# A recommendation tower: late selections over 128 rows, the last chunk's last fields in two parts, new orders, and zero products in another place

## The chip, the cores and the metric

The kernel runs on one core of one Trainium2 chip. The metric is the device time of one execution in microseconds (us). An execution that was also profiled gives the span (from the first to the last instruction), the rows of each engine and the clock that TensorE (PE) was granted.

## The reference, cut to what matters

There are 2048 samples with 39 integer ids each, one for each field. Every field has its own table with 64 numbers a row. The tables have 1000, 1250, 12,500 or 125,000 rows.

```
e[b, f, :] = tbl_f[ids[b, f]]              # 39 fields, 64 numbers each
s = sum(e, axis=-1)                        # one number for a field and sample
z = s[:, ROW] * s[:, COL]                  # all 741 pairs of different fields
h = concat([z, dense_ctx], axis=1)         # 741 + 16 columns
h = maximum(h @ W_top1 + b_top1, 0)        # 757 x 512
h = maximum(h @ W_top2 + b_top2, 0)        # 512 x 256
y = h @ W_top3                             # 256 x 1
```

So only the sum of each table row is needed. The kernel sums whole small tables and looks the sums up; from the large tables it gathers rows and sums them. Everything is float32.

## The kernel before, in words

**Fields and chunks.** The samples form four chunks of 512, each of four tiles of 128. The 28 fields with small tables are "early". The other 11 are "late": nine of them are called a, the last two b. The late fields' rows are gathered from DRAM by GpSimd (`fetch`, line 412), 128 rows at a time; for one, three, four and five a-fields of chunks 0 to 3 the sum is looked up from summed "middle" tables instead.

**Early fields.** An id is split into a shelf (which of 128 partitions) and a slot. SyncE loads tables into four stages. `sum_group` (line 1075) sums them on PE and `split_groups` splits the sums into three bf16 parts. For chunk 0 the shelves are spread over the partitions by PE (`spread`). They are also saved to DRAM (`save_shelves`, line 302), and for chunks 1 to 3 each group of four fields is loaded back broadcast (`load_shelves`, line 322). `onehots` (line 475, VectorE) compares them with the partition number. `lookup` (line 1104, PE) multiplies a one-hot by the table parts: four products with 32 output columns each. ScalarE copies the result, `pick` masks it by the slot, and `sum_lanes` (line 1157) sums the lanes into the bank `early`, which ScalarE copies to `s_early`: three bf16 parts of 28 numbers for each sample.

**Late fields.** `sum_a` and `sum_b` on VectorE sum the gathered rows, `split_a` and `split_b` split them into three parts, PE transposes these (`transpose_a`, line 1181, and `transpose_b`, line 1189), and ScalarE copies them to rows 0 to 26 and 32 to 40 of `s_late`. Row 27 holds ones.

**Pairs.** The 741 pairs and the dense columns are six blocks k of up to 128 rows. In `select_first` (line 1209) and `select_second` (line 1225) PE multiplies `s_early` or `s_late` by a matrix of zeros and ones (in `bc`), which puts the first and the second factor of each pair into a bank. Blocks 0 to 2 take both from `s_early`; the second factors of 3 to 5 and a part of the first of 5 come from `s_late`. These selections of late fields read 27, 28 or 41 rows. ScalarE copies the first factor out, VectorE multiplies (`multiply`, line 551), ScalarE rounds the product (`round_z`) and VectorE takes the remainder (`remainder`).

**Layers.** `layer1(c, k, m)` (line 1261) is three products of 128 x 128 by 128 x 512: high weights with high z, low weights with high z, high weights with low z. There are 24 such calls a chunk. `layer2` (line 1285) does the same for h, eight calls a chunk, and `y` the last layer. `relu1` and `remainder_h` stand between.

**The orders.** Every engine works through its own list, written out by hand at the end of each block: SyncE's transfers from line 351, VectorE's steps from line 619, ScalarE's from line 923 and PE's from line 1319. Semaphores connect them. An engine waits in place, so a step whose input is late holds all that stands behind it. SyncE waits for free stages and for the shelves' save in the same way. `keep(m, n)` (line 1068) issues n products with a zero matrix into bank `ph[m]`; the kernel has 13 of them, eight late in chunk 0 and five in chunk 1.

## Time and profile before

| | us |
|---|---|
| median of 3 runs | 191.74 |
| lowest, highest | 191.49, 193.58 |
| profiled execution | 191.66 |
| its span | 189.9 |
| PE busy (share of the span) | 163.4 (86%) |
| VectorE (DVE) busy | 141.4 (75%) |
| ScalarE (ACT) busy | 123.2 (65%) |
| GpSimd (POOL) busy | 128.6 (68%) |
| mean granted clock of PE | 0.973 of full |
| moved by DMA | 47.03 MB |

The profiled execution lies 1.76 us above its span. A busy time is what an engine's instructions took together. It doesn't say which engine sets the end: that is read from the chain of waits, from the rows in order of time and from what stands behind each idle stretch in square brackets. "L1240" is line 1240 of the kernel. A PE row gives rows x columns of the weights, then the moving operand. PE's products are pipelined, so one product's length (0.39 us) says less than the distance from its start to the next one's start.

### The profile page before, as it was taken

To read this page: it belongs to the slowest core of one execution; us is meant where nothing else is said; L and a number is where in the kernel's file an instruction comes from. 1 tells how busy PE (TensorE), PEld (TensorE's weight loads), DVE (VectorE), ACT (ScalarE), POOL (GpSimd) and SP (SyncE) were. 2 spreads that over 40 slices of the span, in tenths; PEclk is the share of its full clock that TensorE was granted. 3 is DMA by queue.
4 is the path that set the end of the run, shared out by engine and by line. 5 is a ranking of instruction groups with operands and counts; after the bars stand their busy time and mean duration, and the time that the engine had idled before them with its cause. 6 is when DMAs were issued, how large, how long until landed. Compare 5 with 4: busy or idle time off the path is not lost. (4 is left out here: it accounts for less than half of the span.)

```text
span 189.9 us, 3254 instructions
## 1 busy us (share of the span) xinstructions
PE 163.4 (86%) x975; PEld 95.1 (50%) x975; DVE 141.4 (75%) x323; ACT 123.2 (65%) x474; POOL 128.6 (68%) x130
## 2 busy tenths in 40 slices
PE   0877896579979678898889799999999999999994
PEld 0111242225734244666445347776565686765881
DVE  1514236999995599999996989999899987836430
ACT  2795897879958636976624489948767663325413
POOL 6877877877778778777788787778887778720000
PEclk9999999955999999999999999999999999999999
DMA  6999999998999999999999759999811111100000
GB/s 180 344 406 400 403 394 389 381 400 292 328 319 253 242 378 393 398 381 330 208 368 387 290 133 232 383 397 391 319 26 29 29 27 31 28 14 0 3 0 0
DMA packets 14145, 47.03 MB, mean 248 GB/s; under 512 B 3628, under 2 KB 4780, under 8 KB 11312
## 3 DMA queue, kind: packets, MB, share of 16 engines
q1 hardware_dynamic: 9480, 42.47, 63.2%
q0 software_dynamic: 3968, 4.07, 8.3%
q10 hardware_dynamic: 680, 0.28, 0.6%
q8 instruction: 8, 0.13, 0.3%
q14 instruction: 9, 0.07, 0.1%
HBM read 46.56 MB, written 0.25 MB: 247 GB/s over the span
## 5 line engine op out<-in xcount | busy, mean ns | idle before, releaser
L414 POOL DMA_INDIRECT rows<-tab,idc x124 | 127.1, 1025 | 38.5 <-issue 37.5
L1276 PE MATMUL ph<-z_hi,w_hi 128*128 128x512 f32 (+2 forms) x96 | 44.6, 465 | 0.2 <-ACT h L909 0.2
L1280 PE MATMUL ph<-z_lo,w_hi 128*128 128x512 f32 (+2 forms) x96 | 38.8, 405 | 0.6 <-DVE z_lo L567 0.6
L890 ACT ACTIVATE stage<-stage 128x64 f32<-128x64 f32 x160 | 38.5, 246 | 0.7 <-DMA stage<-shelves 0.7
L1277 PE MATMUL ph<-z_hi,w_lo 128*128 128x512 f32 (+2 forms) x96 | 38.4, 400 | 0.0
L890 ACT ACTIVATION_READ_ACCUMULATOR stage<-stage 128x1 f32 x160 | 30.6, 191 | 0.0
L481 DVE TENSOR_SCALAR shelf_b<-shelf_b,fc 128x2048 bf16<-128x2048 bf16 x28 | 21.3, 774 | 9.7 <-DMA shelf_b<-shelf_scratch 5.7
L857 ACT CAST z_hi<-z 128x512 fp32r<-128x512 f32 (+2 forms) x24 | 14.9, 620 | 16.0 <-DVE z L561 14.9
L1276 PEld LDWEIGHTS ph<-z_hi,w_hi 128*128 128x128 f32 (+2 forms) x96 | 18.5, 193 | 10.4 <-issue 6.7
L468 DVE TENSOR_REDUCE msum<-stage 128x32 f32<-128x2048 f32 (+1 forms) x10 | 23.4, 2343 | 0.3 <-DMA stage<-shelves 0.3
L1280 PEld LDWEIGHTS ph<-z_lo,w_hi 128*128 128x128 f32 (+2 forms) x96 | 18.4, 192 | 5.9 <-DVE z_lo L567 1.8
L1277 PEld LDWEIGHTS ph<-z_hi,w_lo 128*128 128x128 f32 (+2 forms) x96 | 18.7, 195 | 2.3
L567 DVE TENSOR_TENSOR z_lo<-z,z_hi 128x512 fp32r<-128x512 f32 (+2 forms) x24 | 16.4, 685 | 1.4 <-ACT z_hi L857 1.4
L800 ACT CAST shelf_b<-ph 128x512 bf16<-128x512 f32 x28 | 14.3, 619 | 4.5 <-PE ph L1247 4.5
L835 ACT CAST picked<-look 128x512 bf16<-128x512 f32 x21 | 12.2, 581 | 7.7 <-PE look L1117 7.3
L1247 PE MATMUL ph<-ids_h,bc 128*128 128x512 bf16 x28 | 10.3, 453 | 6.6 <-DVE ids_h L438 5.4
L513 DVE SCALAR_TENSOR_TENSOR mid_picked<-bc,mid_slot,look 128x98 f32<-128x98 bf16 x52 | 13.4, 311 | 0.8 <-PE look L1176 0.7
L1117 PE MATMUL look<-shelf_b,tparts 128*32 128x512 bf16 x84 | 9.0, 409 | 5.5 <-DVE shelf_b L481 2.6
L1301 PE MATMUL ph<-h,w_hi 128*128 128x512 f32 x32 | 12.9, 404 | 0.5 <-DVE h L616 0.5
L901 ACT ACTIVATE h<-ph 128x512 fp32r<-128x512 f32 x16 | 9.3, 598 | 5.2 <-PE ph L1280 4.7
L1303 PE MATMUL ph<-h,w_hi 128*128 128x512 f32 x32 | 12.6, 395 | 0.0
L1302 PE MATMUL ph<-h,w_lo 128*128 128x512 f32 x32 | 12.6, 395 | 0.0
(105 smaller groups left out, 219.8 us busy)
## 6 DMA issues: line engine op xcount, KB each, us to landing
shelf_b<-shelf_scratch SPq DMA_DIRECT2D x22, 512.0 KB, 11.3
stage<-shelves SPq DMA_DIRECT2D x10, 1024.0 KB, 9.1
stage<-shelves SPq DMA_DIRECT2D x5, 1088.0 KB, 15.8
stage<-group SPq DMA_DIRECT2D x5, 1024.0 KB, 9.3
slot_b<-slot_scratch SPq DMA_DIRECT2D x12, 224.0 KB, 10.3
stage<-group SPq DMA_DIRECT2D x2, 1280.0 KB
rows<-tab,idc POOLq DMA_INDIRECT x124, 5.7
w_raw<-w SPq DMA_DIRECT2D x6, 256.0 KB, 9.4
```

The source lines that it names most:

```text
L414: pool.indirect_dma_start(rows[:, n % ROW_RING, k, :], None, late_tables[k], bass.IndirectOffsetOnAxis(ap=idc[:, at:at + 1], axis=0)).then ...
L468: dve.tensor_reduce(o, stage[:, use % STAGES, 0:n * DIM].rearrange("p (r d) -> p r d", d=DIM), AX.X, ALU.add).then_inc(stage_free[use % ST ...
L481: dve.tensor_scalar(onehot[:, a:b, :], shelf_b[:, a:b, :], fc[:, C_PART:C_PART + 1], None, ALU.is_equal).then_inc(onehot_ready, 1)
L513: dve.scalar_tensor_tensor(out=mid_picked[:, t * WMID:(t + 1) * WMID], in0=slots, scalar=mid_slot[:, s:s + 1], in1=look[:, t * WMID:(t + 1 ...
L567: dve.tensor_tensor(z_lo[0:n, k % ZRING, cs], z[0:n, k % 2, cs], z_hi[0:n, k % ZRING, cs].bitcast(F32), ALU.subtract).then_inc(z_lo_ready, 1)
L800: act.copy(shelf_b[:, f, :], SPREAD_BANKS[f % 3][:, :]).then_inc(shelf_copied, 1)
L857: act.copy(z_hi[0:n, k % ZRING, cs], z[0:n, k % 2, cs]).then_inc(z_hi_ready, 1)
L890: s = act.activation(row, row, ACT.Copy, accum_out=msum[:, i % 2, a + r:a + r + 1])
L1276: pe.matmul(ph[m][:, cs], hi, z_hi[0:n, k % ZRING, cs], start=(k == 0), stop=False)
L1277: pe.matmul(ph[m][:, cs], lo, z_hi[0:n, k % ZRING, cs], start=False, stop=False)
L1280: mm = pe.matmul(ph[m][:, cs], hi, z_lo[0:n, k % ZRING, cs], start=False, stop=(k == KCH - 1 and half != 0))
L1301: pe.matmul(bank[:, cs], hi, h1_hi[:, k, cs], start=(k == 0), stop=False)
```

## The change

- `s_late` gets 128 partitions (64 before). All of them are set to one at the start. The selections of late fields read 128 rows of it and of the selection matrix, whose other rows are zero.
- In the last chunk the b-fields of tiles 0 to 2 and of tile 3 are summed, split, transposed, copied, selected, multiplied and rounded as two parts. Their gathers count on two semaphores.
- The orders of SyncE, VectorE, ScalarE and PE are new. GpSimd's order is the same.
- The 13 zero products are gone. Eight others stand in chunk 0: three ahead of `turn_sums(1)`, two ahead of the first selection and one behind each of the next three.
- Unused code for halves of a chunk is gone from the layers.

The diff, cut to what the text speaks of (the orders' other moves are of the same kind):

```diff
-HALVES = False
+PART_TILES = [0, TILES - 1, TILES]
+LAST_PARTS = len(PART_TILES) - 1
...
-        s_late = sb("s_late", [2 * LANE, CHUNK], BF16)
+        s_late = sb("s_late", [P, CHUNK], BF16)
...
             load_w1(0)
-            load_group(0)
+            for n in range(6):
+                load_group(n)
             load_select()
-            load_group(1)
-            load_w1(1)
-            for n in range(2, 5):
-                load_group(n)
+            load_group(6)
+            for n in range(3):
+                load_piece(0, n)
             save_shelves()
-            for n in range(5, 7):
-                load_group(n)
-            load_w1(2)
-            load_piece(0, 0)
-            load_shelves(1, 0)
-            load_piece(0, 1)
+            for n in range(1, 4):
+                load_w1(n)
             load_mid_shelves(0)
-            for n in range(1, 3):
+            for n in range(2):
                 load_shelves(1, n)
-            load_piece(0, 2)
-            load_w1(3)
-            for n in range(2):
-                load_piece(1, n)
-            load_w1(4)
+            load_piece(1, 0)
+            load_shelves(1, 2)
+            load_piece(1, 1)
+            for n in range(4, 6):
+                load_w1(n)
             load_shelves(1, 3)
             save_slots()
-            load_shelves(1, 4)
-            load_w1(5)
-            load_shelves(1, 5)
+            for n in range(4, 6):
+                load_shelves(1, n)
...
                     for k in range(NA, NL):
-                        fetch(c * TILES + t, k, b_rows_in[c + (HALVES and c == LAST and t >= TILES // 2)])
+                        fetch(c * TILES + t, k, b_rows_in[c + (c == LAST and t >= PART_TILES[1])])
...
             pick(0, 1)
-            sum_piece(0, 1)
-            for n in range(2):
-                multiply(0, n)
+            sum_piece(0, 2)
+            multiply(0, 0)
+            split_w1(1)
             mid_onehots(0)
             remainder(0, 0)
+            onehots(1, 0)
             for n in range(1, 3):
-                onehots(1, n)
-            multiply(0, 2)
-            remainder(0, 1)
+                multiply(0, n)
...
             onehots(2, 2)
-            sum_a(1, 2)
+            remainder(1, 2)
             pick_middle(1, 2)
             sum_a(1, 3)
             split_a(1)
-            remainder(1, 2)
-            for n in range(3, 5):
+            onehots(2, 3)
+            masks(2)
+            multiply(1, 3)
+            onehots(2, 4)
+            remainder(1, 3)
+            multiply(1, 4)
+            for n in range(5, 7):
                 onehots(2, n)
...
-            sum_b(3)
-            split_b(3)
+            sum_b(3, 0)
+            split_b(3, 0)
             remainder(3, 4)
-            multiply(3, 5)
-            remainder(3, 5)
+            sum_b(3, 1)
+            split_b(3, 1)
+            for n in range(2):
+                multiply(3, 5, n)
+            for n in range(2):
+                remainder(3, 5, n)
...
                 if k == 5:
-                    mm = pe.matmul(bank[0:n, :], bc[0:ONE_ROW + 1, O_L1:O_L1 + n], s_late[0:ONE_ROW + 1, :],
-                                   start=False, stop=True)
+                    mm = pe.matmul(bank[0:n, :], bc[:, O_L1:O_L1 + n], s_late[:, :], start=False, stop=True)
...
-                    o, h = O_L2 + (k - 3) * P, RL if k == 5 else RA
-                    mm = pe.matmul(bank[0:n, cs], bc[0:h, o:o + n], s_late[0:h, cs], start=True, stop=True)
+                    o = O_L2 + (k - 3) * P
+                    mm = pe.matmul(bank[0:n, cs], bc[:, o:o + n], s_late[:, cs], start=True, stop=True)
...
             sum_group(6)
-            lookup(0, 4)
+            keep(0, 3, alone=True)
             turn_sums(1)
-            sum_lanes(0, 0)
-            for n in range(5, 7):
+            for n in range(4, 7):
                 lookup(0, n)
-            lookup(1, 0)
-            sum_lanes(0, 1)
+            for n in range(2):
+                sum_lanes(0, n)
+            keep(0, 2, alone=True)
             select_first(0, 0)
+            select_second(0, 0)
+            keep(0, 1, alone=True)
+            select_second(0, 1)
+            keep(0, 1, alone=True)
+            select_second(0, 2)
+            keep(0, 1, alone=True)
...
-            lookup(1, 4)
-            layer1(0, 3, 3)
-            keep(3, 3)
-            lookup(1, 5)
-            keep(3, 5)
+            for n in range(4, 6):
+                lookup(1, n)
             transpose_b(0)
...
             lookup(2, 1)
-            keep(3, 2)
+            for n in range(2, 4):
+                layer1(1, 1, n)
             lookup_middle(1, 2)
-            keep(3, 3)
+            layer1(1, 2, 0)
             lookup(2, 2)
-            layer1(1, 1, 3)
             transpose_a(1)
...
-            layer1(3, 3, 2)
-            transpose_b(3)
-            layer1(3, 3, 3)
-            select_second(3, 5)
-            for n in range(4):
+            for n in range(2, 4):
+                layer1(3, 3, n)
+            transpose_b(3, 0)
+            layer1(3, 4, 0)
+            select_second(3, 5, 0)
+            transpose_b(3, 1)
+            layer1(3, 4, 1)
+            select_second(3, 5, 1)
+            for n in range(2, 4):
                 layer1(3, 4, n)
```

## Rows read from the trace of the kernel before

**Rows 1.** The page: busy tenths and granted clock in 40 slices

```profile
PE   0877896579979678898889799999999999999994
...
PEclk9999999955999999999999999999999999999999
```

**Rows 2.** Chain of waits, 95 to 98: start, length, what

```profile
95.85 0.48 DVE a_sum L521
...
97.46 0.38 PE early L1185 x4
```

**Rows 3.** VectorE in order: start, length, line, wait before it

```profile
63.74 0.99 DVE L481 TENSOR_SCALAR shelf_b<-shelf_b,fc 128x2048 bf16<-128x2048 bf16 x1 [4.09 <-DMA shelf_b<-shelf_scratch]
...
97.23 0.68 DVE L567 TENSOR_TENSOR z_lo<-z,z_hi 122x512 fp32r<-122x512 f32 x1
...
102.83 0.75 DVE L481 TENSOR_SCALAR shelf_b<-shelf_b,fc 128x2048 bf16<-128x2048 bf16 x1 [1.57 <-DMA shelf_b<-shelf_scratch]
```

**Rows 4.** TensorE in order of time around a selection with 128 rows

```profile
90.34 0.40 PE L1280 MATMUL ph<-z_lo,w_hi 128*128 128x512 f32 x1
90.58 0.38 PE L1237 MATMUL pa<-s_early,bc 128*122 128x512 bf16 x1
...
91.03 0.40 PE L1277 MATMUL ph<-z_hi,w_lo 128*128 128x512 f32 x1
```

**Rows 5.** TensorE in order of time around a selection with 41 rows

```profile
174.29 0.40 PE L1280 MATMUL ph<-z_lo,w_hi 128*128 128x512 f32 x1
174.62 0.39 PE L1240 MATMUL pb<-s_late,bc 41*128 41x512 bf16 x1
...
175.27 0.39 PE L1277 MATMUL ph<-z_hi,w_lo 124*128 124x512 f32 x1
```

**Rows 6.** TensorE, a lookup of chunk 2 and the wait before it

```profile
107.27 0.40 PE L1117 MATMUL look<-shelf_b,tparts 128*32 128x512 bf16 x4 [1.14 <-issue]
```

**Rows 7.** TensorE, second transposition of the last chunk and its successor

```profile
173.40 0.39 PE L1196 MATMUL early<-bc,b_parts 128*9 128x128 bf16 x4
173.72 0.50 PE L1276 MATMUL ph<-z_hi,w_hi 128*128 128x512 f32 x1
```

**Rows 8.** GpSimd, the last gather; landing of line 414 gathers, 155 to 175

```profile
166.72 0.94 POOL L414 DMA_INDIRECT rows<-tab,idc  x1 [0.30 <-issue]
DMA to landing us min/median/max: 2.4/2.5/3.6
```

**Rows 9.** VectorE, last two fields: their sum, last split step

```profile
171.18 0.68 DVE L528 TENSOR_REDUCE b_sum<-rows 128x8 f32<-128x512 f32 x1
...
172.73 0.18 DVE L464 TENSOR_TENSOR b_parts<-b_rest,b_parts 128x12 bf16<-128x12 f32 x1
```

**Rows 10.** TensorE, first product of layer1(3,5,0), last of layer2(3)

```profile
177.79 0.40 PE L1276 MATMUL ph<-z_hi,w_hi 128*128 128x512 f32 x1
...
185.91 0.40 PE L1303 MATMUL ph<-h,w_hi 128*128 128x512 f32 x1
```

**Rows 11.** Stretches: length, busy PE, PEld, DVE, ACT, POOL, PEclk, DMA

```profile
35.00:38.00 3.00, 1.23 (x12) 0.37 (x12) 2.96 (x6) 3.00 (x21) 2.39 (x3) 0.87 1.01 369
42.00:47.30 5.30, 5.30 (x15) 3.10 (x15) 5.30 (x8) 5.18 (x36) 4.08 (x5) 0.50 0.86 312
61.80:67.70 5.90, 3.12 (x15) 1.12 (x16) 3.73 (x10) 3.12 (x18) 4.47 (x5) 1.00 1.04 267
97.20:165.00 67.80, 65.74 (x423) 43.01 (x423) 62.55 (x167) 44.41 (x180) 52.69 (x50) 1.00 0.61 202
```

**Rows 12.** ScalarE's and VectorE's first steps on h of chunk 0

```profile
74.31 1.30 ACT L901 ACTIVATE h<-ph 128x512 fp32r<-128x512 f32 x2 [1.44 <-PE ph L1280]
...
75.62 0.67 DVE L616 SCALAR_TENSOR_TENSOR h<-ph,h 128x512 fp32r<-128x512 f32 x1
```

**Rows 13.** Transfers: save of the shelves; landing of line 327 loads

```profile
shelf_scratch<-ids_h SPq DMA_DIRECT2D x1, 128.0 KB, 11.5
...
DMA to landing us min/median/max: 6.4/11.3/29.3
```

More of the change, by code:

```diff
@@ L541, in split_a, with split_b @@
                       a_parts_ready)
[L543 to L544 removed]
+            def split_b(c, part=None):
+                u, ts = c + (part or 0), tiles_of(part)
                 dve.wait_ge(b_paired, u + 1)
@@ L655, in _ @@
             multiply(0, 3)
+            split_w1(3)
+            remainder(0, 3)
             onehots(1, 3)
-            remainder(0, 3)
+            split_w1(4)
             multiply(0, 4)
-            onehots(1, 4)
-            split_w1(4)
-            onehots(1, 5)
+            for n in range(4, 6):
+                onehots(1, n)
+            remainder(0, 4)
             split_w1(5)
-            remainder(0, 4)
             sum_b(0)
@@ L752, in _ @@
             split_b(2)
-            pick(3, 1)
-            sum_piece(4, 1)
+            for n in range(2):
+                pick(3, n)
             multiply(2, 5)
@@ L762, in _ @@
             multiply(3, 0)
-            for n in range(2, 4):
-                remainder_h(2, n)
+            remainder_h(2, 2)
+            sum_a(3, 1)
+            remainder_h(2, 3)
+            sum_piece(4, 2)
             pick_middle(3, 2)
+            remainder(3, 0)
             split_middle(4)
-            sum_a(3, 0)
-            remainder(3, 0)
+            sum_a(3, 2)
             pick_middle(3, 3)
-            sum_a(3, 1)
-            multiply(3, 1)
-            for n in range(2, 4):
-                sum_a(3, n)
+            for n in range(1, 3):
+                multiply(3, n)
             remainder(3, 1)
             pick_middle(3, 4)
-            multiply(3, 2)
+            sum_a(3, 3)
             split_a(3)
@@ L1052, in _ @@
             place_factor(3, 5)
-            place_late_b(3)
-            round_z(3, 5)
+            for n in range(2):
+                place_late_b(3, n)
+            for n in range(2):
+                round_z(3, 5, n)
             for n in range(4):
@@ L1231, in select_second @@
                 if k == 5:
-                    pe.wait_ge(late_b_ready, c + 1 + (half or 0))
+                    pe.wait_ge(late_b_ready, c + 1 + (part or 0))
                 if at >= 2:
@@ L1259, in spread_slots, with layer1 @@
                 mm.then_inc(shelf_spread, 1)
-            def layer1(c, k, m, half=None):
-                n, cs = KROWS[k], columns_of(half)
-                done = c * KCH + k + 1 + (half or 0)
+            def layer1(c, k, m):
+                n = KROWS[k]
+                done = c * KCH + k + (LAST_PARTS if c == LAST and k == KCH - 1 else 1)
                 if m == 0:
@@ L1395, in _ @@
             select_first(1, 0)
-            lookup_middle(1, 0)
-            for n in range(2):
-                select_second(1, n)
             layer2(0, 0, 1)
+            select_second(1, 0)
             for n in range(2):
                 layer2(0, 1, n)
+            select_second(1, 1)
             for n in range(2):
@@ L1468, in _ @@
             select_second(2, 2)
-            for n in range(1, 3):
+            layer1(2, 0, 1)
+            lookup_middle(2, 3)
+            for n in range(2, 4):
                 layer1(2, 0, n)
-            lookup(3, 1)
-            layer1(2, 0, 3)
-            layer1(2, 1, 0)
-            lookup(3, 2)
-            for n in range(1, 4):
-                layer1(2, 1, n)
-            lookup(3, 3)
+            for n in range(2):
+                layer1(2, 1, n)
+            lookup(3, 0)
+            for n in range(2, 4):
+                layer1(2, 1, n)
+            lookup(3, 1)
             transpose_a(2)
@@ L1481, in _ @@
             select_second(2, 3)
+            lookup(3, 2)
+            select_first(2, 4)
             layer1(2, 2, 2)
-            select_first(2, 4)
+            lookup(3, 3)
             layer1(2, 2, 3)
+            layer1(2, 3, 0)
             lookup(3, 4)
             select_second(2, 4)
-            layer1(2, 3, 0)
+            layer1(2, 3, 1)
             lookup(3, 5)
-            for n in range(1, 3):
-                layer1(2, 3, n)
+            select_first(2, 5)
+            layer1(2, 3, 2)
             lookup(3, 6)
@@ L1520, in _ @@
             y(2)
-            select_second(3, 1)
+            for n in range(1, 3):
+                select_second(3, n)
             layer1(3, 0, 1)
             lookup_middle(3, 4)
-            layer1(3, 0, 2)
-            select_second(3, 2)
-            layer1(3, 0, 3)
+            for n in range(2, 4):
+                layer1(3, 0, n)
             for n in range(3):
```

472 lines of the change are left out of this document (219 added, 253 removed).

## The prediction

> **What bounds the kernel now.** I began with the page's slices [rows 1]. TensorE (PE) is 90% busy or more in nearly every slice of the second half, and its granted clock is full everywhere but in slices 9 and 10. So the second half is bound by PE, and something else bounds the first. The chain of waits says where the two meet [rows 2]: up to 97.2 us it runs over VectorE's sums and splits, from the transposition at 97.46 on it stays on PE but for short pieces. VectorE in order of time shows what stands ahead of that [rows 3]. At 63.74 it takes up the sixth group of one-hots of chunk 1, `onehots(1, 5)`, after 4.09 us of waiting for that group's shelves, and from there to the transposition it hardly stops. The kernel is thus three stretches: transfers until 63.7, VectorE until 97.2, PE until the end. Two resources follow close behind. In 97.2 to 165 VectorE is busy 62.55 of 67.80 us [rows 11], so it has 5.2 us in hand. GpSimd gathers one set of rows after the other without a wait; the last gather starts at 166.72 and its rows land 2.4 to 3.6 us later [rows 8]. VectorE sums those fields at 171.18 [rows 9], 0.9 to 2.1 us behind the landing. A faster PE meets these two next.
>
> **The change, part by part.** The span is 189.90 us and the profiled execution took 191.66, so 1.76 lie around the span; 191.66 is also within 0.1 of the median of the runs, 191.74. I sum from the span.
>
> *Selections over 128 rows.* A selection out of `s_late` with 41 rows [rows 5]: from the layer product ahead (174.29) to the second layer product behind (175.27) it is 0.98 us. The same sequence with a selection over 128 rows [rows 4] takes 90.34 to 91.03, 0.69 us, three products 0.23 apart. So a selection with few rows costs 0.29 us beyond its own columns, and the column counts do not change. There are four late selections a chunk (`select_first` 5, `select_second` 3 to 5). In chunk 0 they lie ahead of VectorE's wait at 63.74 and are worth nothing on the path; without that wait they would give 1.2. Of the twelve in chunks 1 to 3, eight stand between full products: 8 x 0.29 = 2.3 us. Four stand in the old order next to a lookup or a lane sum, whose products fill only 32 columns of the array, and share that transition: between 0 and 4 x 0.29, I take half, 0.6. Together 2.9 us, bounds 2.3 and 3.5. Could 128 rows cost something? Rows 4 show a selection that reads all 128 rows whose weights are loaded without a gap in the 0.23 us rhythm, so I take 0. The Trainium skill (TensorE: Matmul & The Clock Gate, Part 3) has it that a weight load overlaps running products only where its row group differs. By that rule each of the twelve would expose a load; the trace disagrees in these rows, and this is a rival below. The memset of `s_late` gets more partitions of the same width; GpSimd then waits for the gather indices anyway, so it costs nothing.
>
> *The last two fields in two parts (three tiles, then one).* Six more short steps on VectorE, hidden since VectorE is busy only about half the time after 165 [rows 1], and one more transposition on PE. From the transposition at 173.40 to its successor it is 0.32 [rows 7], with 0.1 more on that successor, so 0.4 us on the path; bounds 0.3 and 0.5. The two narrower selections have the columns of one. What the split buys is that only the last tile's gathers stand behind the last landing. That floor: rows land at 166.72 + 2.5 = 169.2 (to 170.3). Sum and split of all four tiles took 171.18 to 172.91, 1.73 us [rows 9]; a quarter of the 0.68 us sum saves 0.5, so 1.2. The transposition is at 170.4 to 171.5, then 0.3 + three layer products 0.8 + the small selection 0.1 + six products 1.4, and layer1(3,5,0) starts at 173.0 to 174.1. From there to the end of the span it was 189.90 - 177.79 = 12.1 us [rows 10]. The span can't be under 185.1 to 186.2.
>
> *PE's order up to `transpose_a(1)`.* The new order has one block of `layer1(1, 2, 0)` ahead of it that stood behind: three products, 0.7 us less remaining. The lookups and selections ahead are the same.
>
> *VectorE's order from `onehots(1, 5)` to `split_a(1)`.* Counting both lists, the steps are the same with `remainder(1, 2)` added, 0.68 us by its row at 97.23 [rows 3]. +0.6, since such steps overlap a little; bounds 0 and 0.7.
>
> *The transfer order.* What lands ahead of the shelves of `onehots(1, 5)` is the same set of transfers in both orders; only one 256 KB piece of W1 passes others. SyncE's hold before `load_piece(1, 1)` ends with ScalarE's quarter sums of piece 0, which follow the first rounding of z in both. I take the landing 0.4 earlier, as fewer weights are rounded ahead of those sums. Below lies the save of the shelves, now behind three table pieces; above, a queue that never runs dry: bounds -1.5 and +2.5 us.
>
> *Waits of chunk 1.* The lookup at 107.27 waited 1.14 us [rows 6], behind ScalarE, behind `multiply(1, 4)`, behind VectorE's 1.57 us wait for shelves [rows 3]. The new order multiplies ahead of those one-hots. -1.1; bounds -1.3 and 0.
>
> *Zero products.* The eight new ones stand around the first selections where PE waits, so they cost nothing (8 x 0.46 = 3.7 if that cover were gone, at half clock). Held there, the clock would have been full in 42.0 to 47.3, where it was half [rows 11]; eleven products would come 0.23 earlier each, 2.5 us, but all of it ahead of the 4.09 us wait, so 0 on the path. Thirteen old ones go, eight of them in 61.8 to 67.7. I take 0, upper bound in the second rival.
>
> *The rest of the orders.* List by list I find nothing that must wait, but PE now asks 4 us more of VectorE's 5.2 in hand. I charge 0.6 for new short waits, bounds 0 and 3.
>
> Sum: 189.9 - 2.9 + 0.4 - 0.7 + 0.6 - 0.4 - 1.1 + 0.6 = 186.4, above the gather floor. Plus 1.76: **188.2 us**, its own range 187.0 to 189.4.
>
> **The rivals.**
> *The clock falls in chunk 0.* In 61.8 to 67.7 PE was busy 3.12 of 5.90 us [rows 11], and eight zero products make about 1.9 of that; without them it is busy a fifth of the time. In 35 to 38 it was busy 1.23 of 3.00 us and the clock fell (0.87 on average, then 0.50). The Trainium skill (TensorE: Matmul & The Clock Gate, HAM oscillation) describes exactly this, waits between bursts that send PE back to half clock. A stretch of half clock like the one of 5.3 us puts the layer products of chunk 0 behind by 11 x 0.23 = 2.5 us. ScalarE's first ReLU ended by 74.95 and VectorE took it at 75.62 [rows 12], so 0.7 is covered and VectorE's stretch grows by 1.8: 190.0 us. Against it: a faster PE might still have layer products left then, and the landing could come early.
>
> *The save of the shelves comes too late* (the one that ends slower). It took 11.5 us when issued early [rows 13]. Now it is issued once stage 1 is free, about 28.9, and ends about 40.4; only then do loads of the shelves of chunk 1 go out, 6.4 to 11.3 us to landing [rows 13], 47 to 52. VectorE stands in `onehots(1, 0)`, ahead of `multiply(0, 1)`, from about 43.4. It has 4.1 us of the old wait in hand, and 3.5 us of gain: from a landing at 51.0 on, the kernel is slower than before. With 52.5 to 55 it is 193.5 to 196, say 194.5. Against it: hardly anything is queued when these loads go out, and the lowest landings lie at 6.4.
>
> *VectorE becomes the bound of the second half.* If the new order wastes 2 of its 5.2 us in hand, PE can't be 4 earlier: about 190.0.
>
> *The 0.29 us is not the rows'* (the change does not do what it says). Then 2.9 comes back: 191.1. Against it: rows 4 and 5 differ in row count and little else. With weight loads exposed on top, each 43.01/423 = 0.10 us [rows 11], 12 x 0.10 = 1.2: 192.3.
>
> **How the numbers follow.** Forecast 0.52; clock 0.18; late save 0.10; VectorE 0.10; rows without effect 0.06; unnamed others 0.04. Faster by over 1% means below 189.8, slower above 193.7, and nearer than that this kernel's runs can't tell from no change. The forecast and nearly half of the clock and VectorE cases are faster: 0.65. Slower holds most of the late save and some unnamed: 0.10. The rest, 0.25, is within 1%. Range: 187.0, where the gather floor lies, to 191.0, which takes in the clock and the VectorE cases and leaves the late save, most of the dead rows and a little below, under 2 in 10.
>
> **What would show it.** Selections of line 1240's successor 0.23 apart from their neighbours, and 0.69 us around each. VectorE's wait for the shelves of `onehots(1, 5)` ending at 62 to 64, `transpose_a(1)` at 97 to 98. The granted clock full in 42 to 47, and full or half in 62 to 73 for the first rival. The last gather still at about 166.7 and PE at the second part's transposition by 171 to 172. The forecast fails if the shelves of `onehots(1, 0)` land after 47, or if waits on VectorE above 3 us in sum appear on PE after 98.

## The result: 194.3 us, about 1% slower than before, and the profile after

| | before | after |
|---|---|---|
| median of the runs side by side, us | 191.94 (21 runs, 190.67 to 195.22) | 194.29 (21 runs, 192.25 to 196.39) |
| ratio, 95% interval | | 1.0096 [1.0063, 1.0128] |
| profiled execution, its span | 191.66, 189.90 | 191.60, 189.8 |
| mean granted clock of TensorE in it | 0.973 | 0.944 |

The forecast was 188.2 in a range up to 191.0. The ratio leaves out disturbed runs, so it is a little smaller than that of the medians. The execution that was profiled took less time than any of the 21 that were timed; a second profile of the same kernel, below, is nearer to their median.

From the page of the changed kernel: its slices, and the chain of waits by engine (line 412 is its gather, line 414 before):

```profile
PE   0885988686899599995839989899899999999994
...
PEclk9999999759699969999975999999999999999999
...
PE 35%; POOL 35%; issue 12%; DVE 8%; DMA 5%; ACT 2%; ACTq 0%; DVEq 0%
```

Against [rows 1] one hole in the clock has become four (slices 8 and 9, 11, 15, 21 and 22), and the last of them (about 95 to 104 us) lies right at the point that I had called the start of TensorE's stretch. Of the chain, 35% are GpSimd's gathers. The chain of waits at that point, in order of time:

```profile
88.26 7.90 DMA rows<-tab,idc
96.18 0.56 DVE a_sum L519
...
97.83 0.58 PE early L1184 x4
```

It answers to [rows 2], with a new link: a transfer of gathered rows, issued at 88.26 and landed at 96.16. VectorE in order of time (the bracket is the wait before the instruction):

```profile
60.87 1.47 DVE L479 TENSOR_SCALAR shelf_b<-shelf_b,fc 128x2048 bf16<-128x2048 bf16 x2
...
96.18 0.55 DVE L519 TENSOR_REDUCE a_sum<-rows 128x6 f32<-128x384 f32 x1 [1.91 <-DMA rows<-tab,idc]
```

The first line holds the one-hots (1, 4) and (1, 5), the latter from about 61.6. The wait of 4.09 us [rows 3] has gone, and VectorE is ready for `sum_a(1, 3)` at 94.27. Then it stands for the rows of chunk 1, tile 3. TensorE in order of time, at that point and at a late selection of the last chunk:

```profile
97.83 0.58 PE L1184 MATMUL early<-bc,a_parts 128*27 128x128 bf16 x4 [3.00 <-DVE a_parts L462]
98.34 0.80 PE L1272 MATMUL ph<-z_hi,w_hi 122*128 122x512 f32 x1
98.93 0.63 PE L1273 MATMUL ph<-z_hi,w_lo 122*128 122x512 f32 x1
99.36 0.63 PE L1276 MATMUL ph<-z_lo,w_hi 122*128 122x512 f32 x1
...
170.20 0.40 PE L1276 MATMUL ph<-z_lo,w_hi 122*128 122x512 f32 x1
170.44 0.38 PE L1238 MATMUL pb<-s_late,bc 128*124 128x512 bf16 x1
...
170.88 0.40 PE L1273 MATMUL ph<-z_hi,w_lo 128*128 128x512 f32 x1
```

TensorE idles 3.00 us and then works at half clock: products come 0.43 apart instead of 0.23. The late selection is as forecast: 0.68 us from 170.20 to 170.88, against 0.98 in [rows 5]. Stretches of the changed kernel (length; busy PE, PEld, DVE, ACT, POOL; granted clock; DMA share, GB/s), which answer to [rows 11]:

```profile
42.00:47.30 5.30, 3.77 (x17) 1.90 (x15) 4.33 (x9) 5.16 (x35) 4.16 (x4) 0.96 0.95 376
61.80:67.70 5.90, 4.00 (x22) 2.23 (x22) 5.04 (x12) 4.95 (x22) 4.49 (x5) 0.88 1.04 277
97.00:105.00 8.00, 7.17 (x27) 4.18 (x27) 5.15 (x10) 2.17 (x4) 6.27 (x6) 0.57 1.03 400
```

In 97 to 105 the clock loses 8 x 0.43 = 3.4 us of full-speed work. From the transposition to the end of the span it is 92.0 us against 92.4 before. The sum had 88.7, from 97.7 to 186.4, so 3.7 less than before. The 3.3 us that are missing are about what the half clock takes. Why are those rows late? GpSimd around the 64th gather, the last that `sum_a(1, 3)` needs, in the changed kernel:

```profile
85.39 1.21 POOL L412 DMA_INDIRECT rows<-tab,idc  x1 [0.30 <-issue]
86.90 1.06 POOL L412 DMA_INDIRECT rows<-tab,idc  x1 [0.30 <-issue]
88.26 0.94 POOL L412 DMA_INDIRECT rows<-tab,idc  x1 [0.30 <-issue]
```

and in the kernel before:

```profile
84.23 0.94 POOL L414 DMA_INDIRECT rows<-tab,idc  x1 [0.30 <-issue]
85.47 0.94 POOL L414 DMA_INDIRECT rows<-tab,idc  x1 [0.30 <-issue]
```

Both kernels issue one gather after the other, 0.30 us apart, with no wait for another engine up to here. But a gather takes 0.94 us at the least and often more. Over the first 64, what lies above 0.94 sums to 3.9 us before and 6.7 after, and the 64th starts at 85.47 and 88.26.

### The profile page after: what moved, and what is told of

Its sections match the earlier page's. It is cut to its first block, busy times and chain, and to the rows that moved or that the text cites. A ratio compares the mean times of both kernels' runs of the same rounds, so it can differ in the third digit from the quotient of the medians.

```text
span 189.8 us, 3260 instructions
## 1 busy us (share of the span) xinstructions
PE 161.4 (85%) x971; PEld 97.2 (51%) x971; DVE 142.6 (75%) x331; ACT 123.1 (65%) x476; POOL 130.6 (69%) x130
## 4 chain that ended last, share of the span: by engine, by line
PE 35%; POOL 35%; issue 12%; DVE 8%; DMA 5%; ACT 2%; ACTq 0%; DVEq 0%
POOL rows L412 35%; PE ph L1272 7%; PE ph L1273 6%; PE ph L1276 6%; DMA rows<-tab,idc 4%; PE ph L1285 3%; PE ph L1287 3%; PE ph L1286 3%; DVE msum L466 2%; PE look L1175 2%; PE look L1116 1%; DVE shelf_b L479 1%; DMA idc<-ids_cols 1%; ACT stage L892 1%; PE ph L1295 1%
## 5 line engine op out<-in xcount | busy, mean ns | idle before, releaser
L412 POOL DMA_INDIRECT rows<-tab,idc x124 | 129.1, 1041 | 38.5 <-issue 37.2
L1272 PE MATMUL ph<-z_hi,w_hi 128*128 128x512 f32 (+2 forms) x96 | 46.0, 480 | 0.2 <-ACT h L908 0.2
L1276 PE MATMUL ph<-z_lo,w_hi 128*128 128x512 f32 (+2 forms) x96 | 39.6, 412 | 0.2
L1273 PE MATMUL ph<-z_hi,w_lo 128*128 128x512 f32 (+2 forms) x96 | 39.2, 408 | 0.0
L1272 PEld LDWEIGHTS ph<-z_hi,w_hi 128*128 128x128 f32 (+2 forms) x96 | 19.1, 199 | 8.4 <-issue 4.0
L859 ACT CAST z_hi<-z 128x512 fp32r<-128x512 f32 (+4 forms) x25 | 15.0, 600 | 11.8 <-DVE z L559 11.7
L1276 PEld LDWEIGHTS ph<-z_lo,w_hi 128*128 128x128 f32 (+2 forms) x96 | 19.0, 197 | 6.3 <-DVE z_lo L565 1.9
L1273 PEld LDWEIGHTS ph<-z_hi,w_lo 128*128 128x128 f32 (+2 forms) x96 | 19.2, 200 | 2.7
L565 DVE TENSOR_TENSOR z_lo<-z,z_hi 128x512 fp32r<-128x512 f32 (+4 forms) x25 | 16.4, 664 | 1.1 <-ACT z_hi L859 0.7
L559 DVE TENSOR_TENSOR z<-factor,pb 128x512 f32<-128x512 f32 (+3 forms) x12 | 8.1, 673 | 7.1 <-PE pb L1238 6.1
```

The lines of the kernel that those rows point to most:

```text
L412: pool.indirect_dma_start(rows[:, n % ROW_RING, k, :], None, late_tables[k], bass.IndirectOffsetOnAxis(ap=idc[:, at:at + 1], axis=0)).then ...
L565: dve.tensor_tensor(z_lo[0:n, k % ZRING, cs], z[0:n, k % 2, cs], z_hi[0:n, k % ZRING, cs].bitcast(F32), ALU.subtract).then_inc(z_lo_ready, 1)
L859: act.copy(z_hi[0:n, k % ZRING, cs], z[0:n, k % 2, cs]).then_inc(z_hi_ready, 1)
L1272: pe.matmul(ph[m][:, :], hi, z_hi[0:n, k % ZRING, :], start=(k == 0), stop=False)
L1273: pe.matmul(ph[m][:, :], lo, z_hi[0:n, k % ZRING, :], start=False, stop=False)
L1276: mm = pe.matmul(ph[m][:, :], hi, z_lo[0:n, k % ZRING, :], start=False, stop=(k == KCH - 1))
```

## The experiments

My theory after this result, the gather theory: GpSimd's stream of 124 gathers is the bound, and it meets the rest at three points, the rows of chunk 1, tile 3 (64th gather), of chunk 2, tile 3 (92nd) and the last fields (124th). What TensorE saves turns into waits there. The rivals: the clock alone; the new transfer order; the new compute orders by themselves. Runs of one group below shared a chip and the runs of the kernel before.

### First group: the parts of the change, and the clock (before: 191.92 us)

**Rows alone.** The kernel before with

```diff
-        s_late = sb("s_late", [2 * LANE, CHUNK], BF16)
+        s_late = sb("s_late", [P, CHUNK], BF16)
...
-                    mm = pe.matmul(bank[0:n, cs], bc[0:h, o:o + n], s_late[0:h, cs], start=True, stop=True)
+                    mm = pe.matmul(bank[0:n, cs], bc[:, o:o + n], s_late[:, cs], start=True, stop=True)
```

> The kernel before with the late selections over 128 rows and nothing else. Theory (the rows save 0.29 us of TensorE each and TensorE bounds the kernel after 97 us): about 2.9 us less than the kernel before, 189.0 us. Rival 1 (the rows cost the 0.9% that the changed kernel lost): 2 us more, 194. Rival 2 (something else, such as the gathers, takes the saving back): within 0.5 us of the kernel before.

Measured: 191.19 us, ratio 0.9959 [0.9919, 0.9999]. A gain, but of 0.8 us and not 2.9. Its profile (span 189.5) shows where the rest went, VectorE and TensorE in order of time and the stretch behind:

```profile
96.95 0.55 DVE L521 TENSOR_REDUCE a_sum<-rows 128x6 f32<-128x384 f32 x1 [2.11 <-DMA rows<-tab,idc]
...
98.55 0.58 PE L1185 MATMUL early<-bc,a_parts 128*27 128x128 bf16 x4 [2.26 <-DVE a_parts L464]
```

```profile
97.00:105.00 8.00, 6.45 (x28) 4.02 (x29) 6.87 (x14) 2.71 (x5) 6.17 (x7) 0.79 1.03 378
```

VectorE waits for the same rows in the old orders too. The 64th gather starts at 87.07 here and its rows take 9.9 us to land. The transposition is 1.1 us later than before, and the lower clock behind it takes 8 x 0.21 = 1.7 us.

**Rows taken back.** The changed kernel with the selections over 27, 28 and 41 rows again (the same lines the other way).

> The changed kernel with the late selections back on 27, 28 and 41 rows, all else as changed. Theory (the rows help in the new order too and the orders and the missing zero products cost more than they give): 2 to 3 us slower than the changed kernel, 196.5 to 197 us. Rival (the rows are what made it slower): 192 us or less.

Measured: 196.34 us, ratio 1.0259 [1.0207, 1.0311]. So in the new orders the rows are worth 1.6% by the ratios (1.0259/1.0096), 3.1 us, and 2.0 us by the medians; the sum had 2.9. Without them the rest of the change is 2.6% slower than the kernel before. The rows are not the culprit.

**Zero products taken out of the kernel before** (its 13: `keep(3, 3)`, `keep(3, 5)`, `keep(3, 2)`, `keep(3, 3)`).

> The kernel before without its 13 zero products. Theory (their absence lets the granted clock fall at about 65 and at about 96 us, each time for 5 us or so): a stretch of half clock behind each of the two waits, and 2 to 4 us more than the kernel before, 194 to 196 us. Rival (zero products are idle decoration; the clock holds or its fall is hidden): within 0.5 us of the kernel before.

Measured: 194.37 us, ratio 1.0054 [0.9998, 1.011]. Its stretch behind the first meeting point:

```profile
97.00:104.00 7.00, 7.00 (x20) 3.49 (x20) 5.68 (x11) 2.26 (x4) 5.46 (x6) 0.50 1.04 322
```

Half clock all through, where it was full before: these products had held the clock up at this point. What that is worth is open: 2.5 us by the medians, 0.5% by the ratio, whose interval reaches to none.

**Zero products put into the changed kernel** (19).

```diff
+            keep(3, 4)
             lookup(1, 5)
...
+            keep(3, 6)
             lookup(2, 0)
...
+            keep(3, 9)
             transpose_a(1)
```

> The changed kernel with 19 more zero products in TensorE's three longest waits: 4 ahead of lookup(1, 5), 6 ahead of lookup(2, 0), 9 ahead of transpose_a(1). Theory (the clock that falls behind these waits is what the change lost): the clock is full from 62 us on and the time is 2.5 to 4 us less than the changed kernel's, 190 to 192 us. Rival (the new orders of VectorE, ScalarE and the transfers are what lost it): the same 194.3 us within 0.7, whatever the clock does.

Measured: 195.76 us, ratio 1.024 [1.0202, 1.0278], slower than without them. Its stretches, and TensorE in order of time:

```profile
97.00:105.00 8.00, 6.65 (x38) 3.98 (x37) 7.54 (x15) 3.37 (x6) 6.29 (x6) 1.00 1.03 398
134.00:140.00 6.00, 4.07 (x17) 2.56 (x17) 3.84 (x7) 0.65 (x2) 4.47 (x6) 0.72 0.93 347
```

```profile
135.93 0.59 PE L1184 MATMUL early<-bc,a_parts 128*27 128x128 bf16 x4 [3.85 <-DVE a_parts L462]
```

It came out above both forecasts, and it speaks against the clock alone. The clock is full in 97 to 105, and yet TensorE stands 3.85 us at the next meeting point, for the rows of chunk 2, tile 3, and works at a lower clock behind it.

### Second group: gathers, transfers, parts (before: 191.78 us)

**Eight gathers fewer**, in the changed kernel and in the one before:

```diff
-                    for k in range(FETCHED[c]):
+                    for k in range(int(c < 2), FETCHED[c]):
```

> Left out: in the changed kernel, GpSimd's gathers of late field 0 in chunks 0 and 1 (8 of 124), so that field's embedding counts as zero there; TensorE, VectorE and ScalarE issue all that they issued. Gather theory: the 31st to 64th gather start earlier by 8 x 1.25 = about 10 us at the most, so the rows of chunk 1, tile 3 have landed before VectorE gets to sum_a(1,3): its wait of 1.91 us and TensorE's of 3.00 at 97.83 go, with most of the half clock behind them (97 to 105 at 0.57, about 3.4 us); the later checkpoints (chunk 2, tile 3; the last b fields) have 8 gathers less ahead of them as well. So 188 to 190, at least 4 us under the changed kernel's 194.3. Rival A, order theory (the new orders of VectorE and ScalarE hold TensorE up, whatever GpSimd does): 193 to 195. Rival B, clock alone (each run falls into half clock somewhere, whether rows are late or not): 192 to 194, with waits for gathered rows gone and half clock in chunk 0 and elsewhere unchanged.

> Left out: the same 8 gathers (late field 0 in chunks 0 and 1 counts as zero), in the kernel before. Gather theory: TensorE, not the gathers, set most of that kernel's time, since sum_a(1,3) waited little there; so it gains less than the changed kernel does, 0 to 2 us: 190 to 192. If the gathers bound both kernels alike, it gains 4 us or more (187.5 to 188). Order theory: 191 to 192.

Measured: the changed kernel 188.26 us, ratio 0.9778 [0.9709, 0.9847]; the kernel before 189.73, ratio 0.9892 [0.9836, 0.9948]. The changed kernel gains about 3.1% (0.9778/1.0096), 6 us, the one before 1.1%, 2 us. With gathers in hand the new kernel is the faster one, by 1.2% (the ends of the two intervals just overlap). Stretches of the changed kernel with eight gathers fewer:

```profile
97.00:105.00 8.00, 7.00 (x42) 4.04 (x39) 7.56 (x15) 3.96 (x7) 6.34 (x6) 1.00 1.01 367
...
132.00:140.00 8.00, 8.00 (x46) 4.61 (x44) 7.61 (x10) 4.30 (x8) 6.17 (x7) 1.00 0.83 305
```

Full clock and no wait for rows at either meeting point, with the same work on TensorE, VectorE and ScalarE. The transposition of chunk 1 is no earlier for it, 98.18 against 97.83: VectorE's own list sets it then. The gain lies behind it, 89.1 us to the end of the span against 92.0. In chunk 0 the clock stays as it was in the changed kernel (0.50 in 38 to 42), so the gain isn't from there.

**The old transfer order** in the changed kernel (SyncE's list of the kernel before, whole; its head):

```diff
             load_w1(0)
-            for n in range(6):
-                load_group(n)
+            load_group(0)
             load_select()
...
```

> The changed kernel with SyncE's transfers issued in the order of the kernel before; nothing is left out. Transfer theory (the new order of SyncE fills the queues so that the gathers start or land later in chunks 0 and 1): the 64th gather starts by 87 instead of 88.3 and the time is 192 to 193, 1.5 us or more under 194.3. Contention theory (GpSimd's gathers are stretched by VectorE's operations beside them, whatever SyncE does): the 64th gather starts at 88 or later and the time is 194 to 196; transfers that the new compute order wants sooner than the old transfer order has them can only add.

Measured: 200.26 us, ratio 1.0375 [1.0299, 1.0452]. The 64th gather starts at 87.27, but VectorE in order of time shows what the old order does to the new one:

```profile
70.31 0.69 DVE L568 TENSOR_TENSOR z_lo<-z,z_hi 128x512 fp32r<-128x512 f32 x1 [5.15 <-ACT z_hi L862]
```

ScalarE, ahead of it, had stood 5.17 us for a piece of W1. The transposition of chunk 1 is at 107.81. Both forecasts missed: the time is above either, and the gather came 1.0 us earlier than in the changed kernel. So putting the old transfer order back loses more than it gives, as the new compute orders need the new one. Whether the new transfers delay the gathers by some part of that 1.0 us isn't separated.

**The last fields in one part** in the changed kernel, with the calls for the second part left out.

```diff
-PART_TILES = [0, TILES - 1, TILES]
+PART_TILES = [0, TILES]
```

> The changed kernel with the last b fields of the last chunk in one part again: one sum, one splitting, 4 transpositions, one selection, one product and one rounding instead of two of each; nothing is left out. The prediction priced the parts at +0.4 us net: then this is 193.9, ratio to the changed kernel 0.998. If the parts do what they are for (tile 0 to 2 worked while the last gathers land, nothing exposed at the last splitting), this is slower by what the last landing exposes again, 0.3 to 1.0 us: 194.6 to 195.3. In either case within 1 us, so that the parts don't explain the loss against the kernel before.

Measured: 196.14 us, ratio 1.0135 [1.004, 1.023]. Higher than with the parts, though within the intervals, and the median is above both forecasts. So the parts cost nothing that shows, and may gain.

### Third group: what makes the gathers late (before: 192.14 us)

**Another kind of VectorE instruction.** VectorE forms the one-hots and masks with `tensor_scalar` in bf16 and picks with `tensor_tensor` in bf16. In the traces gathers that overlap a mask last 1.2 us on average before and 1.5 after (six and four gathers), those beside a pick 1.15 and 1.3, those beside a one-hot 1.14 and 1.07, and those beside none of the three 0.95 and 0.97. To test it, the same tiles are read by sums of the same length:

```diff
-                dve.tensor_scalar(onehot[:, a:b, :], shelf_b[:, a:b, :], fc[:, C_PART:C_PART + 1], None,
-                                  ALU.is_equal).then_inc(onehot_ready, 1)
+                dve.tensor_reduce(spare[:, o:o + 4], shelf_b[:, a:b, 0:300].bitcast(F32), AX.X,
+                                  ALU.add).then_inc(onehot_ready, 1)
```

and so for masks and picking.

> The changed kernel with another kind of VectorE instruction in place of the one-hots, the masks and the picking of the early fields: sums over float32 words of the same tiles that last as long (one-hot 0.77 us, masks 0.88 and 0.48, picking 1.2 and 0.9) and write 2 to 5 words a row. So the early fields' values are not picked here; the number of instructions, their places, waits and lengths on every engine stay. Contention theory (gathers on GpSimd stretch from 0.95 to 1.1 to 1.5 us beside those bf16 instructions of VectorE): the excess of the first 64 gathers over 0.94 us falls from 6.7 us to 3 or less, the 64th gather starts by 85 instead of 88.3, and with it go the wait for gathered rows at 96 and the time: 189 to 191. Rival (the gathers are stretched by full transfer queues, or by one another, not by VectorE): the 64th gather starts at 88 or later, 193.5 to 195.5.

> The same replacement in the kernel before: the early fields' values are not picked. Contention theory: its first 64 gathers have 3.9 us of excess, so less can go: 64th gather from 85.5 to 83 or 84, time down by 0.5 to 2 us (190 to 191.3), less than the changed kernel gains. Rival: no change, 191.3 to 192.2, gather 64 at 85.5.

Measured: the changed kernel 188.95 us, ratio 0.9872 [0.9816, 0.9928], 2.2% less than its own 1.0096; the kernel before 189.84, ratio 0.9816 [0.9737, 0.9896]. First that the exchange was a fair one. The groups of the changed kernel (busy us, mean ns of one):

```profile
L479 DVE TENSOR_SCALAR shelf_b<-shelf_b,fc 128x2048 bf16<-128x2048 bf16 x28 | 21.2, 772 | 6.0 <-ACT shelf_b L802 5.0 <-DMA shelf_b<-shelf_scratch 1.0
...
L412 POOL DMA_INDIRECT rows<-tab,idc x124 | 129.1, 1041 | 38.5 <-issue 37.2 <-DMA idc<-ids_cols 1.0 <-DVE a_sum L519 0.3
```

and with the sums in place:

```profile
L480 DVE TENSOR_REDUCE spare<-shelf_b 128x4 f32<-128x600 f32 x28 | 21.2, 770 | 7.2 <-ACT shelf_b L808 5.5 <-DMA shelf_b<-shelf_scratch 1.7
...
L413 POOL DMA_INDIRECT rows<-tab,idc x124 | 120.8, 974 | 38.4 <-issue 37.5 <-DMA idc<-ids_cols 1.0
```

VectorE is as busy as it was (141.5 us against 142.6), the masks and picks last as long too (0.88 and 0.48, 1.2 and 0.9), and the 124 gathers take 120.8 us instead of 129.1. The 64th starts at 83.82 instead of 88.26, and VectorE (in order of time) takes up `sum_a(1, 3)` without a wait for rows:

```profile
95.97 0.55 DVE L525 TENSOR_REDUCE a_sum<-rows 128x6 f32<-128x384 f32 x1
```

The transposition is at 97.64, hardly earlier. The clock in 97 to 105 is 1.00, there is no wait for rows at the second point either, and the span is 186.9. The kernel before gains as well, 1.8%, more than the forecast (0.5 to 2 us, about 1% at the most): its 64th gather moved from 85.47 to 84.18, and a wait for shelves from 4.09 to 2.44. Which of the two is faster with the sums in place isn't settled: the medians say the changed one by 0.9 us, the ratios the other, and the intervals overlap.

The Trainium skill (SBUF — State Buffer, Who interferes with whom) has a mechanism for this: VectorE and GpSimd share a pair of ports, `tensor_scalar` can hold it in its fast modes for the whole instruction, `tensor_reduce` doesn't on this chip, and a transfer that GpSimd issues has its descriptors written through it. By that rule the exchange should shorten the gathers; the trace agrees, 1041 to 974 ns in the mean. The exchange doesn't test it alone. The sums also write far less (4 words a row for 2048 values), and gathers beside a pick, a `tensor_tensor`, shortened as well, from 1.30 to 0.95 us. So that VectorE's bf16 instructions lengthen the gathers is shown, by what way is not.

**The change without its orders**: the kernel before with rows and parts, in the old lists otherwise. On VectorE:

```diff
-            sum_b(3)
-            split_b(3)
+            sum_b(3, 0)
+            split_b(3, 0)
             remainder(3, 4)
-            multiply(3, 5)
-            remainder(3, 5)
+            sum_b(3, 1)
+            split_b(3, 1)
+            for n in range(2):
+                multiply(3, 5, n)
+            for n in range(2):
+                remainder(3, 5, n)
```

> The kernel before with the selections over 128 rows and the last b fields of the last chunk in two parts, in the old orders otherwise: the change without its reordering and its 8 zero products at the front; nothing is left out. If the new orders are what cost the time, this stands with the kernel before with 128 rows (ratio 0.996): 190.5 to 191.5, ratio 0.990 to 0.999. If the parts cost something by themselves, 192 or more.

Measured: 190.57 us, ratio 0.9921 [0.9887, 0.9955]: faster than both kernels. Its profile has the transposition of chunk 1 late and full clock behind it (1.00 in 97 to 105):

```profile
100.05 0.38 PE L1188 MATMUL early<-bc,a_parts 128*27 128x128 bf16 x4 [0.15 <-DVE a_parts L465]
```

Here VectorE comes late by itself (a wait of 3.73 us for shelves at 66.20), so nothing waits for rows, and from the transposition to the end it is 89.7 us against 92.4 before, about what the sum gave the rows. Against this kernel the changed one loses 1.8% (1.0096/0.9921). It differs by the new orders and by the zero products: it has the eight new ones and lacks the thirteen old ones, which this run keeps. Taking those thirteen out of the kernel before had a ratio of 1.0054 [0.9998, 1.011], so a part of the 1.8% may be theirs.

**Without the 8 zero products at the front** of the changed kernel: the five lines of this kind left out.

```diff
-            keep(0, 3, alone=True)
```

> The changed kernel without its 8 products with zeros around the first selections; nothing is left out. The prediction costed them at 0: within 0.5 us of the changed kernel (193.8 to 194.8). Clock rival: they keep TensorE's clock up where the first selections wait, and without them the stretch 42 to 55 falls from 0.74 to 0.96 down to 0.5: 195 to 196.5. By the gather theory a loss ahead of the wait for the rows of chunk 1, tile 3 is taken out of that wait, so that even then it is under 1 us.

Measured: 194.70 us, ratio 1.0168 [1.0117, 1.0218]. By the medians 0.4 us above the changed kernel's 194.29, by the ratios 0.7%, 1.4 us, with intervals that overlap. The clock in 42 to 47.3 falls from 0.96 to 0.66, as the clock rival said. How much of it reaches the end, 0.4 us or 1.4, isn't settled.

### Fourth group: which instruction, and the changed kernel once more (before: 191.59 us)

The exchange shown above, for the one-hots alone; then for masks and picking alone; and the changed kernel itself.

> The changed kernel with sums of the same length in place of the 28 one-hots of the early fields alone (masks and picking stay; the early fields' values are not picked rightly). If every bf16 instruction of VectorE stretches the gathers beside it in like measure, the 28 one-hots (21.2 of the 35.3 us replaced in all) carry 60% of the gain of 5.3 us: about 3 us under the changed kernel of the same chip, first 64 gathers with 3.5 to 5 us of excess. If masks and picking carry it (their gathers were the longest, 1.3 to 1.5 us), 1 us or less and an excess above 5.

> The changed kernel with sums of the same length in place of masks and picking alone (16 instructions, 14.1 of the 35.3 us); the one-hots stay, the early fields' values are not picked. Like measure: about 2 us under the changed kernel, excess of the first 64 gathers 4 to 5.5 us. If masks and picking carry it: 4 us or more under it, excess under 4.

> The changed kernel itself, unaltered, on this chip and in these rounds, as the base for the two runs beside it: 193 to 195.5, ratio to the kernel before 1.006 to 1.016. A second profile of it shows whether the wait for the rows of chunk 2, tile 3, which its first profile had only at 0.64 us on TensorE but four of its variants at 2.1 to 3.9, comes in the unaltered kernel too: by the gather theory in most executions, with a span of 191 to 194.

Measured: sums for the one-hots alone 191.85 us, ratio 0.9986 [0.994, 1.0031]; for masks and picking alone 190.34, ratio 0.9879 [0.9807, 0.995]; the changed kernel again 194.63, ratio 1.0116 [1.0053, 1.0178]. Either exchange gains against the changed kernel beside it, 1.3% and 2.3%. The 16 masks and picks, 40% of the exchanged time, give the larger part. By the medians that is 2.8 and 4.3 us, together more than the 5.3 of all exchanged. And in the profiles the excess of the first 64 gathers (their time above 0.94 us each) is 6.3 us in both, hardly under 6.7, where like measure would have it at 5.5 or less in either; it is 2.3 only with all exchanged. So how the gain is shared between the kinds stays open. The unaltered kernel's second profile has a span of 193.5 and shows what the first one missed. TensorE in order of time:

```profile
98.34 0.38 PE L1184 MATMUL early<-bc,a_parts 128*27 128x128 bf16 x4 [2.11 <-DVE a_parts L462]
...
136.63 0.38 PE L1184 MATMUL early<-bc,a_parts 128*27 128x128 bf16 x4 [3.17 <-DVE a_parts L462]
136.95 0.50 PE L1272 MATMUL ph<-z_hi,w_hi 122*128 122x512 f32 x1
137.28 0.55 PE L1273 MATMUL ph<-z_hi,w_lo 122*128 122x512 f32 x1
137.63 0.63 PE L1276 MATMUL ph<-z_lo,w_hi 122*128 122x512 f32 x1
```

and VectorE's wait that stands behind it, with the two stretches of lower clock:

```profile
135.10 0.48 DVE L519 TENSOR_REDUCE a_sum<-rows 128x5 f32<-128x320 f32 x1 [2.71 <-DMA rows<-tab,idc]
```

```profile
97.00:105.00 8.00, 6.58 (x27) 4.00 (x29) 6.15 (x13) 2.59 (x5) 6.03 (x7) 0.79 0.99 365
134.00:142.00 8.00, 4.98 (x23) 2.89 (x24) 5.07 (x9) 2.09 (x5) 6.17 (x7) 0.79 0.89 322
```

Here the 64th gather starts at 89.93 and the 92nd at 126.98, in the first profile 88.26 and 124.47, and their excess up to the 64th is 8.4 us against 6.7. TensorE waits 2.11 and 3.17 us, and the clock is 0.79 behind each (1.7 us each). At the third meeting point neither profile shows a wait: VectorE takes up the last fields at 171.56 and 175.31 without one, so the last gathers didn't bind. The second wait is also in the profiles of five variants with all their gathers: narrow selections 2.12, zero products 3.85, one part 3.17, no front products 3.13, one-hots exchanged 1.79. The spans of the two profiles of the changed kernel differ by 3.7 us; the timed runs, which leave no rows, lie nearer to the second.

## Why the prediction was wrong, step by step

**What bounds the kernel.** This is the step that failed. I wrote that GpSimd gathers without a wait, and then used the gathers only as a floor for the end, 185.1 to 186.2. An engine that never waits is the first candidate for the bound at every point that needs it, not only at the last. The trace of before would have given it. The 64th gather starts at 85.47 and landed after 8.3 us (those issued between 82 and 89 took 5.5 to 8.6), and VectorE asks for those rows at 95.77: 2.0 us in hand. The 92nd starts at 123.85, gathers issued just ahead landed after 6.2, and VectorE asks at 131.45: at most 1.4 us in hand. My sum wanted TensorE to be some 3 us earlier by then. It could not be, even had the gathers kept their times. And they came 2.8 us later at the first point (4.5 in the second profile). The late rows there hardly moved the transposition, which the sum had at 97.7. They made TensorE's wait ahead of it longer, 3.00 us where the run with eight gathers fewer has 1.00, and the clock fell behind it.

**The landing of the shelves** was priced at -0.4; `onehots(1, 5)` came about 2.1 us earlier, 61.6 instead of 63.74. Nothing of it shows, as VectorE then waited 1.91 us for rows.

**The rest of the orders**, new short waits at +0.6 with bounds 0 and 3, is the term that was mis-sized. In the second profile the transposition of chunk 1 comes 0.7 us later than in the sum (98.34 for 97.7). Behind it stand the wait of 3.17 and two stretches of lower clock of 1.7 each, 6.6 us where the term had 0.6, and the sum's 186.4 has become a span of 193.5. I had named waits on VectorE above 3 us in sum after 98 as the sign of failure. It came in the second profile and not in the first, where they sum to 2.0.

**Why the gathers are longer** is shown in part. In the profiles of old-order kernels the excess of the first 64 gathers is 3.9 to 5.6 us. In those of new-order kernels with all gathers and all bf16 instructions it is 5.9 to 8.5. So the kernel before lies at the low end of its own kind, and one kernel's two profiles differ by 1.7. It isn't that more gathers have a bf16 instruction beside them: 25 of the first 64 overlap a one-hot, mask or pick before and 27 after. Those 25 have 3.3 us of excess and those 27 have 6.1. What in the new lists makes the stretch of each larger wasn't tested.

**Selections over 128 rows.** Right in mechanism and size where TensorE sets the path: 0.68 us around one, forecast 0.69; worth 1.6% in the new orders. In the old ones only 0.4%, since there as well the gathered rows came late and took a part of it (the wait of 2.11 us in the run with the rows alone). The rival that the 0.29 isn't the rows', and the exposed weight loads with it, fell.

**The parts**, +0.4: no cost shows. With them 1.0096 and 0.9921, without them 1.0135 and 0.9959; each pair within its intervals, both to the same side.

**The moved product and the remainder.** The transposition was to come at 97 to 98; it came at 97.83 and 98.34. A hit partly by luck, as the gathered rows and not VectorE's list set it.

**The wait of chunk 1**, -1.1: the wait of 1.14 at 107.27 [rows 6] is gone, TensorE's next wait over 0.5 us is at 110.32 (0.78). But TensorE comes there behind a stretch of half clock, so the run doesn't tell what the order is worth.

**Zero products.** For the eight new ones 0 isn't refuted, but by the ratios they are worth up to 1.4 us. For the thirteen that went I asked only whether the clock falls in 61.8 to 67.7 (it did a little, 0.88); they stood in for the clock at 97 to 105 as well, 1.00 before and 0.57 after. The clock rival had the right mechanism at the wrong place. Keeping the clock up there alone didn't help: TensorE then waited at the next point.

**The rivals.** The late save of the shelves didn't happen. VectorE as the bound of the second half (190.0) is nearest in kind: PE does wait on VectorE, but VectorE waits for rows. My list had no rival for the gathers in the middle, and gave 0.10 to all that ends slower.

**Whether the rest of the sum was sound**: with gathers hardly stretched the changed kernel's span is 186.9, and the sum said 186.4. That run does other work on VectorE, so it is a hint, not a proof.

## What to carry to other kernels

An engine or a queue that works without a pause sets a due time at every point that consumes from it. List those points with the time in hand at each, before pricing anything saved elsewhere. A saving larger than the smallest of them is turned into a wait there, and here also into a lower clock of TensorE behind it. And when orders are redone, ask not only what waits for what, but which instructions now run side by side: GpSimd's list was the same, and its first 64 gathers took 2.8 us longer.

## What I had not expected of the hardware

A gather of GpSimd in the changed kernel took 0.94 us at the least and 1.86 at the most (1.78 for the one at 29.23, beside a mask of 1.28 us for its two halves). Exchanging VectorE's bf16 work for float32 sums of equal length took 8.3 us off 124 gathers. From start to landing the 64th gather took 7.9 us in the changed kernel, 8.3 before and 9.9 in the run with the rows alone, and the 92nd about 8.1 (126.98 to 135.07, second profile), with the DMA engines in full use; in the last stretch, where they are nearly idle, landing took 2.5 us. Zero products that kept TensorE's clock at 1.00 behind a wait (19 of them) made the kernel no faster; the engine then waited 3.85 us at the next point. And two profiled executions of one kernel differed by 3.7 us of span, with the 92nd gather 2.5 us later in the longer one: one profile was not enough to see the second wait.
